# Masked graph attention on one core: one column group for both weight halves, accumulators emptied by ScalarE

## The chip, the core and the metric

One Trainium2 chip, of which the program uses one core. The metric is the device time of one execution in microseconds (us). A step, a tile and a block, as the text uses them, are defined below.

## The reference, cut to what matters

x is 8192 x 128 and adj is an 8192 x 8192 float32 matrix of zeros and ones (about one in five hundred is one). Four heads have 32 features each.

```python
h0 = jnp.maximum(_layernorm(x), 0.0)
h = (h0 @ W).reshape(n, heads, head_dim)
src = jnp.einsum('nhd,d->nh', h, a[:head_dim, 0])
dst = jnp.einsum('nhd,d->nh', h, a[head_dim:, 0])
e = src[:, :, None] + dst.T[None, :, :]
e = jnp.where(e > 0, e, ALPHA * e)
e = jnp.where(adj[:, None, :] > 0, e, NEG_INF)
attn = jax.nn.softmax(e, axis=-1)
out = jnp.einsum('nhm,mhd->nhd', attn, h).reshape(n, heads * head_dim)
return x + layernorm(out) * gamma + beta
```

## The kernel before, in words

**How the attention is written.** The exponential of src_i + dst_j splits into a factor of row i and one of neighbour j, with one pair of factors (called U and V here) for either side of the leaky ReLU's corner. So each neighbour j has, per head, a row of 33 U values and a row of 33 V values (32 features and a one for the denominator). Each is kept as a float16 high half and a float16 low half, so `weights` has per head four groups of 33 columns: U high, V high, U low, V low (132 columns, `WC`). What remains for TensorE is, for each pair of row and neighbour, a mask in fp8: the edges, and per head the edges with a sign that says on which side of the corner they lie. The factors of row i (`coefs`) are multiplied on at the end, the two parts are added, divided by the denominator, normalised and added to x.

**Steps, tiles, blocks.** The rows are treated in 8 blocks of 1024. In a block the kernel goes through the 64 groups of 128 neighbours: a step t = 0 to 511, with k = t mod 64 its number in the block. In a step TensorE works through 8 tiles of 128 rows (`it`), each with a PSUM bank of its own (`acc[it]`), in which it accumulates over the 64 steps.

**TensorE** (`products`, L965 to L988) waits for the masks of the step (L970), and for each tile issues one matmul with the edges as the stationary operand and the U columns of all heads, high and low, as the moving one (L979, 264 columns), then four with a head's mask as the stationary operand and its four groups as the moving one (L984, 132 columns each, 99 for head 3) and one of 33 columns for the last group (L985). A bank takes 512 columns; there are 15 groups of 33 (`FULL`), and the sixteenth is added into the fourteenth. Each matmul loads its own stationary operand. In the first step of a block it first waits until the tile's bank has been emptied (L975), and starts it with two matmuls of 132 columns (L977).

**VectorE** goes through the steps in program order (L799 to L814): the signs of the next step (L718, one head, on odd steps two), on even steps the edges of a unit that comes five units later (L709), then the masks of the step for all four heads (L732). The masks have three buffers (`NMASK`), so L729 waits until TensorE is done with the step three before. After the masks come the leftovers of the block before: in step k = 0 `copy_sums` (L743 to L757), per tile the product of the 15 groups in PSUM with `coefs` into SBUF (L754) and the sum of high and low parts (L740); in k = 1 `add_beta` (L762), and in k = 2 to 9 and 11 to 18 the stages of `finish_rows` (L774 to L791), for half a block each. After the last step all of it runs for the last block.

**ScalarE** makes the signs of the other heads (`signs`, L871 to L881), up to four steps ahead (`DEEP`; L877 waits for the masks of the step four before). **GpSimd** computes the reciprocal standard deviation between two stages (L510 to L513). **SyncE's** queue loads adj (L379), turns the edges with transposing DMAs (L386), loads the sources of a block's signs (L389), and stores the results (L394) at units 12 and 18 of a block (a unit is two steps).

Semaphores: `tile_done` and `masks_used` are counted up by TensorE, `acc_copied` by L754, `parts_added` by L740, `rows_step` chains the stages of `finish_rows`.

Of the kernel before, what the change touches and what calls it, by code (L numbers as in the profile page):

```python
# [9 lines left out]
def bass_gat_preln_kernel(nc, x, adj, W, a, gamma, beta, out):  # L10
# [68 lines left out]
    HI = 4  # L79
    GIB = 4  # L80
# [3 lines left out]
    with ctx:  # L84
# [25 lines left out]
        coefs = sb("coefs", [P, NT, H * 4], fp32)  # L110
# [49 lines left out]
        scaled_sums = sb("scaled_sums", [P, 2, H * 4, HA], fp32)  # L160
# [28 lines left out]
        sums = sums_f.rearrange("p (i h k c) -> p i h k c", h=H, k=2, c=HA)  # L189
        yout = [sums_f[:, q * HB * H * 2 * HA:q * HB * H * 2 * HA + HB * F].rearrange("p (i f) -> p i f", f=F) for q in range(2)]  # L190
# [32 lines left out]
        FULL = H * 4 - 1  # L223
        acc = [bank[i][:, 0:FULL * HA].rearrange("p (m c) -> p m c", c=HA) for i in range(IB)]
# [58 lines left out]
        parts_added = sem("parts_added")  # L283
        spare_clear = sem("spare_clear")
# [68 lines left out]
        def _(sp):  # L353
# [42 lines left out]
            def fast_loads():  # L396

                rows(0)
                for u in range(NADJ):
                    load(u)  # L400
                for u in range(UNITS):
                    b, ub = divmod(u, UB)

                    sp.wait_ge(edges_made, u + 1)
                    if u + NADJ < UNITS:
                        load(u + NADJ)
                    turn(u)
                    if ub == 8:
                        if b + 1 < BLOCKS:
                            sp.wait_ge(hsum_copied, 1)  # L410
                            sp.wait_ge(masks_made, b * NT + 1)
                            rows(b + 1)
                    if ub == 12 and b > 0:
                        store(b - 1, 0)
                    if ub == 18 and b > 0:
                        store(b - 1, 1)
                    if ub == 22:

                        sp.wait_ge(hsum_copied, 1)
# [32 lines left out]
        def _(pool):  # L452
# [13 lines left out]
            nc.gpsimd.memset(scaled_sums[:, :, FULL], 0.0).then_inc(spare_clear, 1)  # L466
# [39 lines left out]
            with pool.If(takes > 0):  # L506

                for b in range(BLOCKS):
                    for q in range(2):
                        pool.wait_ge(rows_step, b * 15 + 1 + q * 7 + 5)  # L510
                        nc.gpsimd.tensor_tensor(row_var, row_mv[:, :, 1], epsc[:, 0:HB], ALU.add).then_inc(var_made, 1)  # L511
                        pool.wait_ge(var_made, b * 2 + q + 1)
                        nc.gpsimd.tensor_tensor(row_rstd, row_var, mhalf[:, 0:HB], ALU.pow).then_inc(rows_step, 1)  # L513
# [7 lines left out]
        def _(dve):  # L521
# [137 lines left out]
            with dve.If(takes > 0):  # L659
# [42 lines left out]
                dve.wait_ge(spare_clear, 1)  # L702
# [33 lines left out]
                def add_parts(b, it):  # L736

                    dve.wait_ge(acc_copied, b * IB + it + 1)
                    parts = scaled_sums[:, it % 2].rearrange("p (h z k) c -> p h z (k c)", z=2, k=2)
                    nc.vector.tensor_tensor(sums[:, it].rearrange("p h k c -> p h (k c)"), parts[:, :, 0], parts[:, :, 1],  # L740
                                            ALU.add).then_inc(parts_added, 1)

                def copy_sums(b):  # L743

                    if b > 0:
                        dve.wait_ge(y_stored, 2 * 16 * b)
                    for it in range(IB):
                        if it < IB - 1:
                            dve.wait_ge(tile_done, b * (IB - 1) + it + 1)
                        else:  # L750
                            dve.wait_ge(masks_used, (b + 1) * NT)
                        if b * IB + it >= 2:
                            dve.wait_ge(parts_added, b * IB + it - 1)
                        nc.vector.tensor_tensor(scaled_sums[:, it % 2, 0:FULL], acc[it], over(coefs[:, b * IB + it, 0:FULL], HA), ALU.mult).then_inc(acc_copied, 1)  # L754
                        if it > 0:
                            add_parts(b, it - 1)
                    add_parts(b, IB - 1)  # L757

# [5 lines left out]
                def finish_rows(b, q, stage):  # L764

                    if stage == 5:
                        return

                    its = slice(q * HB, (q + 1) * HB)
                    dve.wait_ge(rows_step, b * 15 + 1 + q * 7 + stage)  # L770
                    if stage == 0:
                        dve.wait_ge(y_made_half, b * 2 + q)
                        dve.wait_ge(parts_added, b * IB + (q + 1) * HB)
                        last = nc.vector.tensor_tensor(uu, sums[:, its, :, 0], sums[:, its, :, 1], ALU.add)  # L774
                    if stage == 1:
                        last = nc.vector.reciprocal(e0, uu[:, :, :, HD])  # L776
                    if stage == 2:
                        last = nc.vector.tensor_tensor(feat.rearrange("p i (h c) -> p i h c", c=HD), uu[:, :, :, 0:HD], over(e0, HD), ALU.mult)  # L778
                    if stage == 3:
                        for i in range(HB):  # L780
                            last = nc.vector.bn_stats(row_st[:, i], feat[:, i])  # L781
                    if stage == 4:
                        for i in range(HB):
                            last = nc.vector.bn_aggr(row_mv[:, i], row_st[:, i])  # L784
                    if stage == 6:
                        for i in range(HB):
                            last = nc.vector.scalar_tensor_tensor(feat[:, i], feat[:, i], row_mv[:, i, 0:1], gam[:, :], ALU.subtract, ALU.mult)  # L787
                    if stage == 7:
# [10 lines left out]
                for t in range(STEPS):  # L799
# [6 lines left out]
                    if b > 0:  # L806
                        if k == 0:
                            copy_sums(b - 1)
                        if k == 1:
                            add_beta(b - 1)  # L810
                        if 2 <= k < 10:
                            finish_rows(b - 1, 0, k - 2)
                        if 11 <= k < 19:
                            finish_rows(b - 1, 1, k - 11)  # L814
                copy_sums(BLOCKS - 1)
                add_beta(BLOCKS - 1)
                for q in range(2):
                    for stage in range(8):
                        finish_rows(BLOCKS - 1, q, stage)
# [4 lines left out]
        def _(act):  # L824
# [26 lines left out]
            co = coefs[:, :, :].rearrange("p t (h z k) -> p h z k t", z=2, k=2)  # L851
            for z in range(2):
                nc.scalar.activation(co[:, :, z, 0], yv[:, 0], ACT.Exp, scale=1.0 - SLOPE)
                last = nc.scalar.activation(co[:, :, z, 1], yv[:, 1], ACT.Exp, scale=SLOPE - 1.0)
# [8 lines left out]
            with act.If(takes > 0):  # L863
# [18 lines left out]

                act.wait_ge(steep_made, 1)
                for t in range(STEPS):
                    signs(t)
            with act.Else():
# [3 lines left out]
        def _(pe):  # L890
# [61 lines left out]
            with pe.If(takes > 0):  # L952
# [12 lines left out]
                def products(t):  # L965
# [3 lines left out]
                    w = weights[:, k].rearrange("p h m c -> p (h m) c")  # L969
                    pe.wait_ge(masks_made, t + 1)  # L970
                    for it in range(IB):
                        cols = slice(it * P, (it + 1) * P)
                        if k == 0:
                            if b > 0:
                                pe.wait_ge(acc_copied, (b - 1) * IB + it + 1)  # L975
                            for m in range(2):
                                nc.tensor.matmul(acc[it][:, m::4], tiny[:, :], mean_rows[:, :, :], start=m == 0, stop=False,  # L977
                                                 skip_group_check=True)
                        nc.tensor.matmul(acc[it][:, ::2], edge_cols[:, group % 2, j, cols], w[:, 0:4 * H:2], start=False, stop=False,  # L979
                                         skip_group_check=True)  # L980
                        for h in range(H):
                            parts = slice(4 * h, min(4 * h + 4, FULL))
                            mB = maskB[:, t % NMASK, h, cols]
                            last = nc.tensor.matmul(acc[it][:, parts], mB, w[:, parts], start=False, stop=False, skip_group_check=True)  # L984
                        last = nc.tensor.matmul(acc[it][:, FULL - 2], mB, w[:, FULL], start=False, stop=False, skip_group_check=True)  # L985
# [29 lines left out]
```

## Time and profile before

| | us |
|---|---|
| median of 3 runs | 1771.53 (1768.88 to 1774.29) |
| the profiled execution | 1768.23 |
| its span, first to last instruction | 1766.6 |
| TensorE busy | 1601.0 (91%) |
| VectorE busy | 1620.9 (92%) |
| ScalarE busy | 1419.9 (80%) |
| DMA queue 1 | 81.4% of 16 engines' span |

TensorE's matmuls overlap and each row's duration includes its way through the array, so its busy time is not the time in which it streams columns; the distance from one start to the next is what a matmul costs. The granted clock is 1.0 where TensorE runs at 2.4 GHz and 0.5 where it runs at 1.2 GHz.

### The profile page before, as it was taken

The page shows a single profiled execution, that of the slowest core. Times are in us where ns is not written, and L with a number is a line of the kernel's source. Part 1 is how long each engine was busy: PE and PEld are TensorE (multiplying, and loading weights), DVE is VectorE, ACT ScalarE, POOL GpSimd, SP SyncE. Part 2 cuts the span into 40 slices and gives each one's busy share as a digit, 9 for nine tenths or more (in the row PEclk, how much of TensorE's full clock was granted, in tenths as well). Part 3 has the DMA queues.
Part 4 walks back from the last instruction along what each step waited for, and adds up shares of the span by engine and source line. Part 5 has one row for each costly group of instructions (what it writes and reads, how often), then busy time and mean ns, then how long its engine had stood idle before and what let it go on. Part 6 is the DMA issues. An engine that isn't in the chain of part 4 may idle for free. (4 is left out here: it accounts for less than half of the span.)

```text
span 1766.6 us, 55928 instructions
## 1 busy us (share of the span) xinstructions
PE 1601.0 (91%) x25159; PEld 1493.0 (85%) x25159; DVE 1620.9 (92%) x2228; ACT 1419.9 (80%) x1414; POOL 76.9 (4%) x82
## 2 busy tenths in 40 slices
PE   5708999999998999999998999999998999989994
PEld 5707899889997899889997899888997899979994
DVE  6578799999999999999999999999999999999896
ACT  6457789689896898789996799778996899879890
POOL 4000000010000000010000000000000100000000
PEclk9758999999999999999999999999999999999997
DMA  3328999799997999899996989879987989878940
GB/s 100 117 74 245 240 225 244 183 248 240 235 215 181 268 234 233 204 233 242 240 216 183 265 222 232 224 202 242 239 221 197 255 216 236 225 191 210 238 125 14
DMA packets 370864, 369.00 MB, mean 209 GB/s; under 512 B 275520, under 2 KB 300992, under 8 KB 370624
## 3 DMA queue, kind: packets, MB, share of 16 engines
q1 hardware_dynamic: 369584, 364.89, 81.4%
q8 instruction: 198, 3.24, 0.8%
q10 hardware_dynamic: 1040, 0.52, 0.1%
q14 instruction: 42, 0.34, 0.1%
HBM read 293.80 MB, written 4.46 MB: 169 GB/s over the span
## 5 line engine op out<-in xcount | busy, mean ns | idle before, releaser
L984 PE MATMUL psum<-weights,maskB 128*128 128x132 f16 (+1 forms) x16384 | 1513.8, 217 | 0.0
L984 PEld LDWEIGHTS psum<-weights,maskB 128*128 128x128 fp8e4 x16384 | 1265.6, 96 | 93.0
L979 PE MATMUL psum<-weights,edge_cols 128*128 128x264 f16 x4096 | 1145.5, 280 | 51.4 <-DVE maskB L732 50.5
L879 ACT ACTIVATE below<-s_first,steep 128x1024 fp8e4<-128x1024 f32 x640 | 679.6, 1137 | 127.2 <-DVE maskB L732 122.8
L879 ACT ACTIVATE below<-hbig,steep 128x1024 fp8e4<-128x1024 f32 x640 | 679.8, 1137 | 121.6 <-DVE maskB L732 117.0
L985 PE MATMUL psum<-weights,maskB 128*128 128x33 f16 x4096 | 743.7, 182 | 0.0
L732 DVE TENSOR_TENSOR maskB<-below,edge_cols 128x2048 uint16<-128x2048 uint16 x512 | 623.1, 1217 | 78.2 <-PE psum L985 31.7
L979 PEld LDWEIGHTS psum<-weights,edge_cols 128*128 128x128 fp8e4 x4096 | 403.6, 99 | 60.1 <-DVE maskB L732 59.3
L985 PEld LDWEIGHTS psum<-weights,maskB 128*128 128x128 fp8e4 x4096 | 402.6, 98 | 0.0
L709 DVE TENSOR_SCALAR region<-region 128x2048 uint8<-128x2048 f32 x256 | 312.9, 1223 | 10.8 <-DMA region<-in_adj_dram 10.7
L718 DVE TENSOR_SCALAR below<-s_first,negd 128x1024 uint8<-128x1024 f32 x384 | 274.8, 743 | 0.0
L718 DVE TENSOR_SCALAR below<-hbig,negd 128x1024 uint8<-128x1024 f32 x384 | 274.4, 742 | 0.0
L511 POOL TENSOR_TENSOR hbig<-hbig,epsc 128x4 f32<-128x4 f32 x16 | 17.0, 1060 | 1635.9 <-DVE hbig L784 1635.9
L977 PE MATMUL psum<-mean_rows,tiny 128*128 128x132 bf16 x128 | 19.1, 233 | 63.0 <-DVE maskB L732 51.4
L977 PEld LDWEIGHTS psum<-mean_rows,tiny 128*128 128x128 bf16 x128 | 7.9, 99 | 66.7 <-issue 51.6
L754 DVE TENSOR_TENSOR scaled_sums<-psum,coefs 128x495 f32<-128x495 f32 x64 | 42.4, 672 | 14.3 <-PE psum L985 7.7
L868 ACT ACTIVATE weights<-maskB 128x528 f32 x32 | 19.9, 654 | 23.3 <-DVE maskB L671 23.3
L513 POOL TENSOR_TENSOR hbig<-hbig,mhalf 128x4 f32<-128x4 f32 x16 | 38.6, 2411 | 1.3
L917 PE MATMUL psum<-below 128*128 128x128 f32 x128 | 32.1, 344 | 4.1 <-ACT sd L841 4.1
L832 ACT ACTIVATE weights<-weights,below 128x128 f32<-128x128 f32 x64 | 25.3, 487 | 10.2 <-POOL below L484 10.2
L917 PEld LDWEIGHTS psum<-below 128*128 128x128 f32 x128 | 22.0, 215 | 5.5 <-issue 5.5
L740 DVE TENSOR_TENSOR hbig<-scaled_sums 128x264 f32<-128x264 f32 x64 | 26.4, 423 | 0.0
(84 smaller groups left out, 319.4 us busy)
## 6 DMA issues: line engine op xcount, KB each, us to landing
region<-in_adj_dram SPq DMA_DIRECT2D x256, 1024.0 KB, 8.1
s_first<-sd_scratch SPq DMA_DIRECT2D x4, 2048.0 KB, 10.6
hbig<-sd_scratch SPq DMA_DIRECT2D x4, 2048.0 KB, 9.7
edge_cols<-region SPq DMA_TRANSPOSE x256, 7.9
hbig<-in_x_dram SPq DMA_DIRECT2D x8, 512.0 KB, 7.6
out_dram<-hbig SPq DMA_DIRECT2D x16, 256.0 KB, 4.2
weights<-in_x_dram SPq DMA_DIRECT2D x7, 512.0 KB, 7.3
weights<-in_x_dram ACTq DMA_DIRECT2D x1, 512.0 KB, 4.6
```

The source lines that it names most:

```text
L513: nc.gpsimd.tensor_tensor(row_rstd, row_var, mhalf[:, 0:HB], ALU.pow).then_inc(rows_step, 1)
L709: nc.vector.tensor_scalar(rows8[:, u % NROW], adj_in[:, u % NADJ], 0.0, MINUS, ALU.is_gt, ALU.mult).then_inc(edges_made, 1)
L718: last = nc.vector.tensor_scalar(below8[:, t % DEEP, h], s_rows[b % 2][:, h], negd[:, k:k + 1, h], PLUS, ALU.is_lt, ALU.mult)
L732: nc.vector.tensor_tensor(maskB16[:, t % NMASK], below16[:, t % DEEP], cols16[:, group % 2, j].unsqueeze(1).broadcast_to([P, H, BI // 2]), ...
L740: nc.vector.tensor_tensor(sums[:, it].rearrange("p h k c -> p h (k c)"), parts[:, :, 0], parts[:, :, 1], ALU.add).then_inc(parts_added, 1)
L754: nc.vector.tensor_tensor(scaled_sums[:, it % 2, 0:FULL], acc[it], over(coefs[:, b * IB + it, 0:FULL], HA), ALU.mult).then_inc(acc_copied, 1)
L879: last = nc.scalar.activation(below[:, t % DEEP, h], s_rows[b % 2][:, h], ACT.Sigmoid, bias=steep[:, k:k + 1, h], scale=-STEEP, saturate=F ...
L917: nc.tensor.matmul(ph[t // 4][:, (t % 4) * F:(t % 4 + 1) * F], hnT[:, st % 2, t], Wsb, start=True, stop=True)
L977: nc.tensor.matmul(acc[it][:, m::4], tiny[:, :], mean_rows[:, :, :], start=m == 0, stop=False, skip_group_check=True)
L979: nc.tensor.matmul(acc[it][:, ::2], edge_cols[:, group % 2, j, cols], w[:, 0:4 * H:2], start=False, stop=False, skip_group_check=True)
L984: last = nc.tensor.matmul(acc[it][:, parts], mB, w[:, parts], start=False, stop=False, skip_group_check=True)
L985: last = nc.tensor.matmul(acc[it][:, FULL - 2], mB, w[:, FULL], start=False, stop=False, skip_group_check=True)
```

## The change

TensorE: the high and the low half of a group now go into the same 33 columns of PSUM, by two matmuls one after the other. A tile's bank holds 8 groups (264 columns). The edges' matmul of 264 columns becomes two of 132, and each head's four groups become two matmuls of 66 columns; the extra one of 33 columns is gone. ScalarE, after its signs of step k = 3 of the next block, copies the eight banks into `sums` in SBUF; VectorE's `copy_sums` and `add_parts` are gone, and `finish_rows` has a new first stage that multiplies half a block of `sums` (4 tiles, 1056 columns) by `coefs` in SBUF. `add_beta` goes to k = 4, the stages to k = 5 to 13 and 14 to 22, the first store of a block from unit 12 to unit 14.

```diff
-        FULL = H * 4 - 1
-        acc = [bank[i][:, 0:FULL * HA].rearrange("p (m c) -> p m c", c=HA) for i in range(IB)]
+        acc_f = [bank[i][:, 0:H * 2 * HA] for i in range(IB)]
+        acc = [acc_f[i].rearrange("p (h k c) -> p h k c", k=2, c=HA) for i in range(IB)]
@@ sync
-                    if ub == 12 and b > 0:
+                    if ub == 14 and b > 0:
                         store(b - 1, 0)
@@ gpsimd
-            nc.gpsimd.memset(scaled_sums[:, :, FULL], 0.0).then_inc(spare_clear, 1)
@@ vector
-                def copy_sums(b): ...
-                def add_parts(b, it): ...
                     if stage == 0:
                         dve.wait_ge(y_made_half, b * 2 + q)
-                        dve.wait_ge(parts_added, b * IB + (q + 1) * HB)
+                        dve.wait_ge(acc_copied, b * IB + (q + 1) * HB)
+                        last = nc.vector.tensor_tensor(sums_m[:, its], sums_m[:, its],
+                                                       over(coefs[:, b * IB + q * HB:b * IB + (q + 1) * HB], HA), ALU.mult)
+                    if stage == 1:
                         last = nc.vector.tensor_tensor(uu, sums[:, its, :, 0], sums[:, its, :, 1], ALU.add)
...
-                        if k == 0:
-                            copy_sums(b - 1)
-                        if k == 1:
+                        if k == 4:
                             add_beta(b - 1)
-                        if 2 <= k < 10:
-                            finish_rows(b - 1, 0, k - 2)
-                        if 11 <= k < 19:
-                            finish_rows(b - 1, 1, k - 11)
-                copy_sums(BLOCKS - 1)
+                        if 5 <= k < 14:
+                            finish_rows(b - 1, 0, k - 5)
+                        if 14 <= k < 23:
+                            finish_rows(b - 1, 1, k - 14)
@@ scalar
-            for z in range(2):
-                nc.scalar.activation(co[:, :, z, 0], yv[:, 0], ACT.Exp, scale=1.0 - SLOPE)
-                last = nc.scalar.activation(co[:, :, z, 1], yv[:, 1], ACT.Exp, scale=SLOPE - 1.0)
+            nc.scalar.activation(co[:, :, 0], yv[:, 0], ACT.Exp, scale=1.0 - SLOPE)
+            last = nc.scalar.activation(co[:, :, 1], yv[:, 1], ACT.Exp, scale=SLOPE - 1.0)
...
+                def copy_sums(b):
+                    if b > 0:
+                        act.wait_ge(y_stored, 2 * 16 * b)
+                    for it in range(IB):
+                        if it < IB - 1:
+                            act.wait_ge(tile_done, b * (IB - 1) + it + 1)
+                        else:
+                            act.wait_ge(masks_used, (b + 1) * NT)
+                        nc.scalar.activation(sums_t[:, it], acc_f[it], ACT.Copy).then_inc(acc_copied, 1)
                 for t in range(STEPS):
                     signs(t)
+                    if t >= NT and t % NT == FLUSH_K:
+                        copy_sums(t // NT - 1)
+                copy_sums(BLOCKS - 1)
@@ tensor
-                                nc.tensor.matmul(acc[it][:, m::4], tiny[:, :], mean_rows[:, :, :], start=m == 0, stop=False,
+                                nc.tensor.matmul(acc[it][:, :, m], tiny[:, :], mean_rows[:, :, :], start=m == 0, stop=False,
                                                  skip_group_check=True)
-                        nc.tensor.matmul(acc[it][:, ::2], edge_cols[:, group % 2, j, cols], w[:, 0:4 * H:2], start=False, stop=False,
-                                         skip_group_check=True)
+                        for z in range(2):
+                            nc.tensor.matmul(acc[it][:, :, 0], edge_cols[:, group % 2, j, cols], w[:, :, z, 0:HA], start=False, stop=False,
+                                             skip_group_check=True)
                         for h in range(H):
-                            parts = slice(4 * h, min(4 * h + 4, FULL))
-                            mB = maskB[:, t % NMASK, h, cols]
-                            last = nc.tensor.matmul(acc[it][:, parts], mB, w[:, parts], start=False, stop=False, skip_group_check=True)
-                        last = nc.tensor.matmul(acc[it][:, FULL - 2], mB, w[:, FULL], start=False, stop=False, skip_group_check=True)
+                            for z in range(2):
+                                last = nc.tensor.matmul(acc[it][:, h], maskB[:, t % NMASK, h, cols], w[:, h, z], start=False, stop=False,
+                                                        skip_group_check=True)
```

`coefs` shrinks to the 8 factors per tile, `scaled_sums` and two semaphores go, and the counts of `rows_step` follow the new number of stages (GpSimd's step comes after six stages of a half, not five).

## Rows read from the trace of the kernel before

**Rows 1.** The page: busy time by engine, and the granted clock in 40 slices.

```profile
PE 1601.0 (91%) x25159; PEld 1493.0 (85%) x25159; DVE 1620.9 (92%) x2228; ACT 1419.9 (80%) x1414; POOL 76.9 (4%) x82
PEclk9758999999999999999999999999999999999997
```

**Rows 2.** Windows: us, busy per engine (instructions), PEclk, DMA share, GB/s.

```profile
141.00:339.00 198.00, 193.94 (x3091) 181.61 (x3092) 177.21 (x197) 172.50 (x163) 0.00 (x0) 0.97 0.88 228
739.30:938.90 199.60, 192.53 (x3092) 179.14 (x3090) 191.38 (x248) 170.19 (x161) 8.40 (x4) 0.99 0.92 228
820.00:880.00 60.00, 60.00 (x984) 56.38 (x983) 56.48 (x64) 55.34 (x53) 0.00 (x0) 1.00 0.94 228
...
141.00:147.40 6.40, 6.28 (x66) 5.79 (x67) 6.03 (x7) 6.31 (x6) 0.00 (x0) 0.61 1.19 282
```

**Rows 3.** Timeline of TensorE inside a block: start us, us, instruction.

```profile
699.88 0.28 PE L979 MATMUL psum<-weights,edge_cols 128*128 128x264 f16 x1
699.99 0.38 PE L984 MATMUL psum<-weights,maskB 128*128 128x132 f16 x4
700.21 0.18 PE L985 MATMUL psum<-weights,maskB 128*128 128x33 f16 x1
700.24 0.28 PE L979 MATMUL psum<-weights,edge_cols 128*128 128x264 f16 x1
```

**Rows 4.** Timeline of VectorE, first and last of two steps (six instructions) without a wait.

```profile
809.35 0.75 DVE L718 TENSOR_SCALAR below<-hbig,negd 128x1024 uint8<-128x1024 f32 x1
...
814.74 0.75 DVE L718 TENSOR_SCALAR below<-hbig,negd 128x1024 uint8<-128x1024 f32 x1
```

**Rows 5.** Timeline of VectorE where a block ends: first copy, and what follows the copies.

```profile
736.84 1.25 DVE L754 TENSOR_TENSOR scaled_sums<-psum,coefs 128x495 f32<-128x495 f32 x2 [0.38 <-PE psum L985]
...
745.39 0.75 DVE L718 TENSOR_SCALAR below<-hbig,negd 128x1024 uint8<-128x1024 f32 x1
```

**Rows 6.** Groups of VectorE's leftovers in one block, 739.3 to 938.9 us (busy, mean ns).

```profile
L790 DVE SCALAR_TENSOR_TENSOR hbig<-hbig 128x128 f32<-128x128 f32 x8 | 2.3, 346 | 0.0
L787 DVE SCALAR_TENSOR_TENSOR hbig<-hbig,gam 128x128 f32<-128x128 f32 x8 | 2.3, 345 | 0.0
...
L781 DVE BATCH_NORM_STATS2 hbig<-hbig 128x6 f32<-128x128 f32 x8 | 1.7, 280 | 0.0
L774 DVE TENSOR_TENSOR hbig<-hbig 128x528 f32<-128x528 f32 x2 | 1.4, 701 | 0.0
L778 DVE TENSOR_TENSOR hbig<-hbig 128x512 f32<-128x512 f32 x2 | 1.4, 684 | 0.0
L762 DVE TENSOR_TENSOR hbig<-hbig,bet 128x1024 f32<-128x1024 f32 x1 | 1.2, 1221 | 0.0
...
L784 DVE BATCH_NORM_AGGREGATE hbig<-hbig 128x2 f32<-128x6 f32 x8 | 0.7, 157 | 0.0
L776 DVE RECIPROCAL hbig<-hbig 128x16 f32<-128x16 f32 x2 | 0.5, 247 | 0.0
```

**Rows 7.** VectorE's longest wait in the same block: us in total, times, longest us.

```profile
DVE maskB L732 <- DMA edge_cols<-region: 5.1, 3, 2.5
```

**Rows 8.** Timeline of TensorE just after the clock's rise in the first block.

```profile
147.25 0.28 PE L979 MATMUL psum<-weights,edge_cols 128*128 128x264 f16 x1
...
147.62 0.28 PE L979 MATMUL psum<-weights,edge_cols 128*128 128x264 f16 x1
```

**Rows 9.** Groups of ScalarE: its reads of PSUM.

```profile
L839 ACT ACTIVATE hbig<-psum 128x512 f32<-128x512 f32 x16 | 8.7, 596 | 18.7 <-PE psum L918 18.7
L841 ACT ACTIVATE sd<-psum 128x64 f32<-128x64 f32 x8 | 1.8, 230 | 0.0
```

**Rows 10.** Timeline of the end: last matmul, and the first addition of either half.

```profile
1742.45 0.18 PE L985 MATMUL psum<-weights,maskB 128*128 128x33 f16 x1
...
1749.96 0.71 DVE L774 TENSOR_TENSOR hbig<-hbig 128x528 f32<-128x528 f32 x1
...
1756.81 0.71 DVE L774 TENSOR_TENSOR hbig<-hbig 128x528 f32<-128x528 f32 x1
```

More of the change, by code:

```diff
@@ L79, in bass_gat_preln_kernel @@
     HI = 4
+    FLUSH_K = 3
     GIB = 4
@@ L109, in bass_gat_preln_kernel @@
         negd = sb("negd", [P, NT, H], fp32)
-        coefs = sb("coefs", [P, NT, H * 4], fp32)
+        coefs = sb("coefs", [P, NT, H * 2], fp32)
         ident = sb("ident", [P, P], fp32)
@@ L159, in bass_gat_preln_kernel @@
         expV = ex[:, NT * H:2 * NT * H].rearrange("p (t h) -> p t h", h=H)
-        scaled_sums = sb("scaled_sums", [P, 2, H * 4, HA], fp32)
         def ln_buffers(region, at):
@@ L189, in bass_gat_preln_kernel @@
         sums = sums_f.rearrange("p (i h k c) -> p i h k c", h=H, k=2, c=HA)
+        sums_t = sums_f.rearrange("p (i m) -> p i m", i=IB)
+        sums_m = sums_f.rearrange("p (i m c) -> p i m c", i=IB, c=HA)
         yout = [sums_f[:, q * HB * H * 2 * HA:q * HB * H * 2 * HA + HB * F].rearrange("p (i f) -> p i f", f=F) for q in range(2)]
@@ L282, in bass_gat_preln_kernel @@
         tile_done = sem("tile_done")
-        parts_added = sem("parts_added")
-        spare_clear = sem("spare_clear")
         acc_copied = sem("acc_copied")
@@ L509, in _ @@
                     for q in range(2):
-                        pool.wait_ge(rows_step, b * 15 + 1 + q * 7 + 5)
+                        pool.wait_ge(rows_step, b * 17 + 1 + q * 8 + 6)
                         nc.gpsimd.tensor_tensor(row_var, row_mv[:, :, 1], epsc[:, 0:HB], ALU.add).then_inc(var_made, 1)
@@ L700, in _ @@
                 dve.wait_ge(sd_stored, 16)
-                dve.wait_ge(spare_clear, 1)
                 def edges(u):
@@ L734, in masks @@
                                             ALU.bitwise_and).then_inc(masks_made, 1)
[L736 to L757, printed above, removed]
                 def add_beta(b):
@@ L764, in finish_rows @@
                 def finish_rows(b, q, stage):
-                    if stage == 5:
+                    its = slice(q * HB, (q + 1) * HB)
+                    if stage == 6:
                         return
-                    its = slice(q * HB, (q + 1) * HB)
-                    dve.wait_ge(rows_step, b * 15 + 1 + q * 7 + stage)
+                    dve.wait_ge(rows_step, b * 17 + 1 + q * 8 + stage)
                     if stage == 0:
                         dve.wait_ge(y_made_half, b * 2 + q)
-                        dve.wait_ge(parts_added, b * IB + (q + 1) * HB)
+                        dve.wait_ge(acc_copied, b * IB + (q + 1) * HB)
+                        last = nc.vector.tensor_tensor(sums_m[:, its], sums_m[:, its],
+                                                       over(coefs[:, b * IB + q * HB:b * IB + (q + 1) * HB], HA), ALU.mult)
+                    if stage == 1:
                         last = nc.vector.tensor_tensor(uu, sums[:, its, :, 0], sums[:, its, :, 1], ALU.add)
-                    if stage == 1:
+                    if stage == 2:
                         last = nc.vector.reciprocal(e0, uu[:, :, :, HD])
-                    if stage == 2:
+                    if stage == 3:
                         last = nc.vector.tensor_tensor(feat.rearrange("p i (h c) -> p i h c", c=HD), uu[:, :, :, 0:HD], over(e0, HD), ALU.mult)
-                    if stage == 3:
+                    if stage == 4:
                         for i in range(HB):
                             last = nc.vector.bn_stats(row_st[:, i], feat[:, i])
-                    if stage == 4:
+                    if stage == 5:
                         for i in range(HB):
                             last = nc.vector.bn_aggr(row_mv[:, i], row_st[:, i])
-                    if stage == 6:
+                    if stage == 7:
                         for i in range(HB):
                             last = nc.vector.scalar_tensor_tensor(feat[:, i], feat[:, i], row_mv[:, i, 0:1], gam[:, :], ALU.subtract, ALU.mult)
-                    if stage == 7:
+                    if stage == 8:
                         for i in range(HB):
@@ L806, in _ @@
                     if b > 0:
-                        if k == 0:
-                            copy_sums(b - 1)
-                        if k == 1:
+                        if k == 4:
                             add_beta(b - 1)
-                        if 2 <= k < 10:
-                            finish_rows(b - 1, 0, k - 2)
-                        if 11 <= k < 19:
-                            finish_rows(b - 1, 1, k - 11)
-                copy_sums(BLOCKS - 1)
+                        if 5 <= k < 14:
+                            finish_rows(b - 1, 0, k - 5)
+                        if 14 <= k < 23:
+                            finish_rows(b - 1, 1, k - 14)
                 add_beta(BLOCKS - 1)
                 for q in range(2):
-                    for stage in range(8):
+                    for stage in range(9):
                         finish_rows(BLOCKS - 1, q, stage)
@@ L850, in _ @@
             act.wait_ge(y_made, 1)
-            co = coefs[:, :, :].rearrange("p t (h z k) -> p h z k t", z=2, k=2)
-            for z in range(2):
-                nc.scalar.activation(co[:, :, z, 0], yv[:, 0], ACT.Exp, scale=1.0 - SLOPE)
-                last = nc.scalar.activation(co[:, :, z, 1], yv[:, 1], ACT.Exp, scale=SLOPE - 1.0)
+            co = coefs[:, :, :].rearrange("p t (h k) -> p h k t", k=2)
+            nc.scalar.activation(co[:, :, 0], yv[:, 0], ACT.Exp, scale=1.0 - SLOPE)
+            last = nc.scalar.activation(co[:, :, 1], yv[:, 1], ACT.Exp, scale=SLOPE - 1.0)
             last.then_inc(coefs_made, 1)
@@ L968, in products @@
                     group, j = divmod(t, GJ)
-                    w = weights[:, k].rearrange("p h m c -> p (h m) c")
+                    w = weights_all[:, k].rearrange("p h (z m) -> p h z m", z=2)
                     pe.wait_ge(masks_made, t + 1)
```

## The prediction, made before the changed kernel ran

> **What bounds the kernel now.** First the page: TensorE is busy 91% of the time, VectorE 92%, and the clock is at its upper level, 2.4 GHz, nearly throughout [rows 1]. Two engines that close cannot be ranked by a mean, so I read by stages. The windows [rows 2] say that a block takes 199.6 us and that VectorE is busy in 191.4 of them. Inside the block, from 820 to 880 us, it is the other engine: TensorE is busy for 60.00 of 60 us, with 984 matmuls, 61.0 ns each, while VectorE has 3.5 us to spare.
>
> So a tile of six matmuls takes 0.366 us on TensorE and a step 2.928, and the timeline says where it goes [rows 3]. A tile holds 264 + 3 x 132 + 99 + 33 = 792 columns, 330 ns at 2.4 GHz; 36 ns, 6 for each matmul, are no columns. They are not spread evenly: the 264 columns take 110 ns by themselves and 0.11 to 0.12 in the trace, the four of L984 (495 columns, 206 ns) take 0.22, so 3.5 ns over for each, and the 33 columns of L985 (14 ns) take 0.03.
>
> VectorE needs 5.39 us for two steps (809.35 to 814.74, [rows 4]), 2.695 for one, 172.5 for 64. Its leftovers of a block are 8.6 us of copies (736.84 to 745.39, [rows 5]) and `finish_rows` with `add_beta`: the eight groups of [rows 6] sum to 11.5 us, and since an instruction starts some 0.08 us before the one ahead of it ends (the copies of [rows 5] show it: 1.25 us for two of 672 ns), 15 handovers take 1.2 of that away, 10.3 us. With the 5.1 us in which it waited for the turned edges [rows 7] that makes 196.5 of 199.6. So **a block is VectorE's work**, although TensorE sets the pace in the middle of it: VectorE falls behind in the first twenty steps, and TensorE waits for masks there.
>
> **The change, part by part.**
>
> *TensorE.* The columns stay at 792, the matmuls go from 6 to 10 a tile: two of 132 and eight of 66. No row has 66 columns. From below: no matmul of the loop follows another by less than the 0.03 us of L985 [rows 3], and 132 columns with 2 ns over take 57, so 2 x 57 + 8 x 30 = 354 ns. From above: the whole surplus of the 264 columns, up to 8 ns, on each, 2 x 63 + 8 x 35.5 = 410. With L984's 3.5 ns it is 2 x 58.5 + 8 x 31 = 365; with the mean of 6 it is 390. I take 58.5 and 32: near L984, the row of like form, with 1 ns added because 66 columns (27.5 ns) leave the next stationary operand hardly more time to load than L985 takes. That is a **tile of 373 ns, a step of 2.984 us**, 0.056 more than now, 29 us of TensorE over 512 steps.
>
> The two matmuls of L977 stay: 16 of 132 columns at 58.5 ns, 0.94 us in a block's first step.
>
> The Trainium skill (TensorE: Matmul & The Clock Gate, Back-to-back issue gap) gives a sustained spacing of about 81 ns for pairs of weight load and matmul at N = 128; by it today's step could not be as short as it is. The trace does not agree: four such pairs pass in 0.22 us here.
>
> *VectorE.* The copies go: 8.6 us, and the 0.38 us of waiting before them [rows 5]. The scaling comes back in SBUF, twice 1056 columns: 528 take 0.70 and 1024 take 1.22 [rows 6], so 1.25 each and 2.4 for both, less the handovers. VectorE's work is then 172.5 + 10.3 + 2.4 = 185.2 us a block, 190.3 with the same waits.
>
> *ScalarE.* Eight copies of 264 columns: 64 columns of PSUM take 0.230 us and 512 take 0.596 [rows 9], so 0.39 each, 3.1 us a block, on an engine that is 80% busy [rows 1]. In its program they stand behind the signs of step 67 (k = 3) and wait for TensorE's last step of the block. VectorE may make the masks of step 68 only when TensorE has finished step 65, two steps later, 6.9 us; ScalarE's three signs for it are done 4 us after that last step (1.1 us each, by the window's 55.34 us for 53, [rows 2]). So the copies cost nothing, and their cover is the four steps of `below`; without it they cost up to 3.1 us a block, 22 in all. A reload of the function table on either side, should the copy need one, would hide in the same place. A copy (0.39) is about as quick as a tile (0.37), so each bank is free long before TensorE comes round to it, where now it follows VectorE's 1.1 us per tile.
>
> *What is late next.* From k = 4 to 22 VectorE has 19 x 2.695 + 12.7 = 63.9 us of work, TensorE 19 x 2.984 = 56.7. Three mask buffers let VectorE be two steps ahead, less the mask in the making, 5.9 - 1.2 = 4.7 us. TensorE starves for 63.9 - 56.7 - 4.7 = 2.5 us. A block is 64 x 2.984 + 0.94 + 2.5 = **194.4 us**.
>
> *SyncE, GpSimd, setup.* The first store waits for a stage that ends in k = 13, and unit 14 comes with step 18, so nothing queued behind it is held up. GpSimd has the same two instructions per half. The setup loses a memset and two activations that lie beside loads; I give them nothing, and at most 2 us.
>
> *The end.* The last matmul ends at 1742.6, the span 24 us later [rows 10]. Afterwards `add_beta` is done before that point, the fourth copy 1.1 us before it, each half takes 6.85 (1749.96 to 1756.81) + 1.3 us, and the 2.9 us of the last store follow: 16.3 + 2.9 - 1.1 = 18.1.
>
> *The sum.* The 141.0 us of setup stay. The first block has no leftovers and took 198.0 us [rows 2]: 198.0 + 64 x 0.056 = 201.6. Seven blocks of 194.4 are 1360.8. With 18.1 the span is 1721.5; the profiled execution is 1.6 over its span, so **1723 us**, against 1768.2 now, 2.6% less. The median of the runs before is 3.3 us above the profiled one; I add nothing for that. What a measurement can tell from no change is 0.3%, 5 us.
>
> **The rivals.**
>
> *A, small matmuls cost more (slower).* The place is the eight matmuls of 66 columns, where a stationary operand must be loaded about every 30 ns and the second matmul adds into columns that the first has just written. Set equal to today's span the same sum gives a step of 3.10 us, a tile of 387 ns: it decides from 5.7 ns over the columns per matmul. With today's mean of 6 the kernel takes 1775 us, with the upper bound of 410 ns 1857. For it speaks that mean; against it, that a good part of the mean belongs to the short L985 and the long L979.
>
> *B, issue bounds.* The 61.0 ns per matmul could be the rate at which instructions reach the array. Ten then cost 610 ns a tile, and the kernel 2680 us. Against it: with the clock at its lower level (share 0.61 in the first 6.4 us, [rows 2]) matmuls ran slower than that and instructions could pile up, yet a tile right after the rise takes 0.37 us [rows 8], as later ones do, and L985 is followed after 0.03 us. The Trainium skill has such a rule (same page, Wait — 56ns, not 53.3ns?): about 62 ns of sequencer time per matmul where hardware decode is off, and a floor of about 25 ns in any case. The short spacings speak against the first; the mean of 61.0 is what keeps it alive.
>
> *C, the transfers hold it.* The DMA engines' share is 0.92 in the block and 0.94 in its middle [rows 2], some 186 us of work. If they can't pass 0.94 and VectorE's waits for edges grow, a block stays at 198 us: 1748.
>
> *D, small matmuls are cheap.* At 354 ns a step is 2.83 us and VectorE bounds the block at 190.3, TensorE the first one at 192: 1685.
>
> **How the numbers follow.** The forecast has 0.45, A 0.27, B 0.03, C 0.12, D 0.13. Faster are D, C and nearly all of the forecast, 0.63; slower are B and nearly all of A, 0.29; between lie their edges, 0.08. The range goes from 1682 (D) to 1820 (most of A) and leaves out B, A's upper end and what may lie below D. The forecast's own range is 1705 to 1755.
>
> **What would show it.** Ten matmuls a tile, those of 66 columns about 32 ns apart, a tile in 0.373 us inside a block; no wait of TensorE on a copy; ScalarE's copies at 0.39 us; VectorE's scaling at 1.25 us, 16 times; blocks of 194 us, with TensorE waiting for masks only up to k = 23; 18 us at the end. I am wrong if a tile takes over 387 ns, or if a block stays near 200 us while TensorE has room.

## The result, and the profile after

The changed kernel takes 2004.2 us (median of 4 runs, 1996.9 to 2012.4) where the kernel before took 1770.2 in the same comparison: 13.3% slower, ratio 1.133, 95% interval 1.130 to 1.136. The forecast was 1723. The profiled execution has a span of 2009.6 us.

The page of the changed kernel, first by engine, then its DMA queue of instructions, then three groups (busy, mean ns | idle before, what ended it):

```profile
PE 1671.2 (83%) x41543; PEld 1648.2 (82%) x41543; DVE 1592.4 (79%) x2116; ACT 1447.2 (72%) x1476; POOL 80.3 (4%) x81
...
q8 instruction: 326, 5.34, 1.1%
...
L971 PE MATMUL psum<-weights,maskB 128*128 128x66 f16 x32768 | 1591.1, 195 | 178.9 <-issue 178.9
...
L967 PE MATMUL psum<-weights,edge_cols 128*128 128x132 f16 x8192 | 1177.8, 225 | 62.8 <-issue 62.8
...
L730 DVE TENSOR_TENSOR maskB<-below,edge_cols 128x2048 uint16<-128x2048 uint16 x512 | 625.6, 1222 | 346.7 <-PE psum L971 321.8 <-DMA edge_cols<-region 15.4 <-issue 8.9
```

Against [rows 1], both engines are less busy than before, TensorE 83% and VectorE 79%. VectorE now waits 321.8 us for TensorE, and TensorE idles 241.7 us for "issue": nothing that the profile records as a semaphore, a tile or an engine. Before, no matmul of the main loop was held up for that reason.

The waits, with count and longest in us:

```profile
DVE maskB L730 <- PE psum L971: 321.8, 258, 4.3
...
PE psum L971 <- issue: 178.9, 126, 3.5
PE psum L967 <- issue: 62.8, 43, 3.1
```

So they are 169 pauses, up to 3.5 us. TensorE's timeline shows where one lies, and that the tiles between are as they should be:

```profile
606.49 0.28 PE L967 MATMUL psum<-weights,edge_cols 128*128 128x132 f16 x2
606.61 0.41 PE L971 MATMUL psum<-weights,maskB 128*128 128x66 f16 x8
606.86 0.28 PE L967 MATMUL psum<-weights,edge_cols 128*128 128x132 f16 x2
606.98 0.23 PE L971 MATMUL psum<-weights,maskB 128*128 128x66 f16 x2
608.46 0.35 PE L971 MATMUL psum<-weights,maskB 128*128 128x66 f16 x6 [1.25 <-issue]
```

A tile takes 0.37 us (606.49 to 606.86; the median of all 4096 tiles is 0.375), against 0.366 in [rows 3]. The pause falls in the middle of a tile, between the two matmuls of the first head and those of the second, where the program waits for nothing: the masks of all four heads are waited for once a step.

**Where the pauses lie.** I took from the trace every start of TensorE that comes over 0.2 us after the one before, after 160 us: 168 of them, 274 us in all. From one to the next it is 128 matmuls in 102 cases, 384 in 41, 512 in 11 and 256 in 7 (of 167). 128 matmuls with their 128 weight loads are 256 instructions, and queue 8 carried 326 transfers of 16 KB each: the 41543 matmuls and as many weight loads of the page are nearly 325 times 256. (In the kernel before, 25159 of each are nearly 197 times 256, and it had 198 transfers.) Between 600 and 637 us, boundaries of such blocks beside the transfers (starts and landings in us, from the same trace):

```
last matmul of a block   next starts   transfer of queue 8 before it
607.01                   608.46        606.07 to 607.15
613.19                   615.23        612.76 to 613.85
619.95                   (no pause)    616.38 to 617.52
625.12                   (no pause)    620.13 to 621.09
629.89                   631.43        628.79 to 629.97
636.22                   637.38        635.02 to 636.11
```

Of the 150 pauses over 0.9 us, eight in ten end 1.25 to 1.55 us after such a transfer has landed. A block now lasts 12.8 tiles, 4.8 us, where it lasted 21.3 tiles, 7.8 us, before. That is **theory 1: TensorE runs out of instructions**, since the next block of 256 is not there when the last is used up. Theory 1a, in what follows, adds a reason: the transfer that brings the block waits behind the kernel's own transfers.

The Trainium skill (Runtime: NRT & Kernel Launch, Instruction fetch mechanics) describes this refill in 16 KiB blocks of 256 instructions, and calls the cost of crossing a boundary mostly hidden. The trace agrees with the size of the blocks; hidden they are in the kernel before, and not in this one.

The rest of the change did what it should. ScalarE's copy and VectorE's scaling, and windows of one block and of the end:

```profile
L865 ACT ACTIVATE hbig<-psum 128x264 f32<-128x264 f32 x64 | 23.7, 391 | 52.0 <-PE psum L971 52.0
...
L748 DVE TENSOR_TENSOR hbig<-hbig,coefs 128x1056 f32<-128x1056 f32 x16 | 20.0, 1251 | 5.7 <-ACT hbig L865 5.6
```

```profile
863.10:1085.90 222.80, 198.82 (x5139) 196.61 (x5136) 187.74 (x234) 173.04 (x169) 8.40 (x4) 0.98 0.81 205
1991.10:2009.60 18.50, 0.22 (x7) 0.10 (x4) 12.16 (x40) 0.65 (x2) 2.42 (x4) 0.64 0.10 31
```

The block takes 222.8 us where [rows 2] had 199.6, and it is among the shortest (222.8 to 242.7 from one block's first matmul to the next's); the end takes 18.5 where [rows 10] had 24.

### The profile page after: what moved, and what is told of

Read it like the earlier page. It is cut to its first block and busy times, and to the rows that moved or that the text cites. A ratio compares the mean times of both kernels' runs of the same rounds, so it can differ in the third digit from the quotient of the medians.

```text
span 2009.6 us, 88589 instructions
## 1 busy us (share of the span) xinstructions
PE 1671.2 (83%) x41543; PEld 1648.2 (82%) x41543; DVE 1592.4 (79%) x2116; ACT 1447.2 (72%) x1476; POOL 80.3 (4%) x81
## 5 line engine op out<-in xcount | busy, mean ns | idle before, releaser
L971 PE MATMUL psum<-weights,maskB 128*128 128x66 f16 x32768 | 1591.1, 195 | 178.9 <-issue 178.9
L971 PEld LDWEIGHTS psum<-weights,maskB 128*128 128x128 fp8e4 x32768 | 1461.2, 99 | 211.3 <-issue 211.3
L967 PE MATMUL psum<-weights,edge_cols 128*128 128x132 f16 x8192 | 1177.8, 225 | 62.8 <-issue 62.8
L730 DVE TENSOR_TENSOR maskB<-below,edge_cols 128x2048 uint16<-128x2048 uint16 x512 | 625.6, 1222 | 346.7 <-PE psum L971 321.8
L967 PEld LDWEIGHTS psum<-weights,edge_cols 128*128 128x128 fp8e4 x8192 | 534.4, 98 | 50.7 <-issue 50.7
L964 PE MATMUL psum<-mean_rows,tiny 128*128 128x132 bf16 x128 | 18.5, 228 | 52.3 <-DVE maskB L730 52.3
L865 ACT ACTIVATE hbig<-psum 128x264 f32<-128x264 f32 x64 | 23.7, 391 | 52.0 <-PE psum L971 52.0
L512 POOL TENSOR_TENSOR hbig<-hbig,mhalf 128x4 f32<-128x4 f32 x16 | 44.2, 2764 | 1.3
L748 DVE TENSOR_TENSOR hbig<-hbig,coefs 128x1056 f32<-128x1056 f32 x16 | 20.0, 1251 | 5.7 <-ACT hbig L865 5.6
L670 DVE TENSOR_TENSOR maskB<-hbig,edge_cols 128x528 f32 x32 | 20.5, 702 | 4.2 <-DVE weights L677 3.8
L813 ACT ACTIVATE hbig<-psum 128x512 f32<-128x512 f32 x16 | 8.7, 595 | 20.7 <-PE psum L905 20.7
```

Source lines behind the costliest of these rows:

```text
L670: nc.vector.tensor_tensor(xw[2 * q + k], haug[:, bass.ds(g * WG, WG)], ex[:, bass.ds(g * WG, WG), :].unsqueeze(3).broadcast_to([P, WG, H, ...
L730: nc.vector.tensor_tensor(maskB16[:, t % NMASK], below16[:, t % DEEP], cols16[:, group % 2, j].unsqueeze(1).broadcast_to([P, H, BI // 2]), ...
L865: nc.scalar.activation(sums_t[:, it], acc_f[it], ACT.Copy).then_inc(acc_copied, 1)
L964: nc.tensor.matmul(acc[it][:, :, m], tiny[:, :], mean_rows[:, :, :], start=m == 0, stop=False, skip_group_check=True)
L967: nc.tensor.matmul(acc[it][:, :, 0], edge_cols[:, group % 2, j, cols], w[:, :, z, 0:HA], start=False, stop=False, skip_group_check=True)
L971: last = nc.tensor.matmul(acc[it][:, h], maskB[:, t % NMASK, h, cols], w[:, h, z], start=False, stop=False, skip_group_check=True)
```

## The experiments

**One part alone, then the other.** In `pe_alone` TensorE is as in the changed kernel, and VectorE empties the banks as before, with one multiplication a tile:

```diff
-    nc.vector.tensor_tensor(scaled_sums[:, it % 2, 0:FULL], acc[it], over(coefs[:, b * IB + it, 0:FULL], HA), ALU.mult)
-    if it > 0:
-        add_parts(b, it - 1)
+    nc.vector.tensor_tensor(sums_m[:, it], acc_m[it], over(coefs[:, b * IB + it], HA), ALU.mult)
```

> The changed TensorE part alone (ten matmuls a tile, both halves into the same columns); VectorE empties and scales the banks as before, without the addition. Theory 1 (pauses of TensorE at every 128th matmul, where a new run of 256 instructions begins): the pauses stay, some 170 of 1.2 to 2.8 us, and the kernel takes 1990 to 2030 us. Rival (the loss comes with the copies by ScalarE or the moved stages): it is back near 1770.

Measured: 2005.1 us, ratio 1.133 (1.130 to 1.135), and the same pauses:

```profile
PE psum L968 <- issue: 171.3, 119, 3.2
PE psum L964 <- issue: 52.5, 39, 2.7
```

The whole loss is TensorE's part. It also shows that moving the copies to ScalarE brings nothing beside it: 2005 and 2004 us. VectorE waits 285 us for TensorE here, so its work is not what bounds this kernel.

In `copy_alone` TensorE's six matmuls and fifteen groups stay. A float32 copy of all fifteen groups would take 15.8 KB of a partition, and `scaled_sums` gives back 4.2, so ScalarE writes the low halves as float16 and VectorE adds them in a stage of its own:

```diff
+    nc.scalar.activation(sums_t[:, it, 0:3], three[it][:, :, 0], ACT.Copy)
+    nc.scalar.activation(low[:, 0:3], three[it][:, :, 1], ACT.Copy)
+    nc.scalar.activation(sums_t[:, it, 3], bank[it][:, 12 * HA:14 * HA], ACT.Copy)
+    nc.scalar.activation(low[:, 3, 0:HA], bank[it][:, 14 * HA:15 * HA], ACT.Copy).then_inc(acc_copied, 1)
@@ finish_rows
+    if stage == 0: ... nc.vector.tensor_tensor(sums_m[:, its], sums_m[:, its], low16[:, its], ALU.add)
```

> The other part alone: TensorE's six matmuls a tile as before, ScalarE copies the banks (high halves in float32, low halves in float16), VectorE adds, scales and finishes half a block at a time. Theory 1: no pauses of over 1 us at every 128th matmul, and the copies' gain of the prediction shows, some 5 us a block less the extra addition: 1725 to 1745 us. Rival (ScalarE's copies cost masks): 1770 or more.

Measured: 1733.2 us, ratio 0.979 (0.977 to 0.981). TensorE has no idle time by issue in the loop; blocks take 194.6 to 197.4 us. The other part of the change is worth 37 us by itself.

**The number of instructions, not where they write.** `split1` to `split4` are the kernel before with the matmul of one to four heads in two, in their own columns:

```diff
+    halves = [parts]
+    if h < 4:   # 1, 2, 3 in the others
+        halves = [slice(4 * h, 4 * h + 2), slice(4 * h + 2, parts.stop)]
+    for part in halves:
+        last = nc.tensor.matmul(acc[it][:, part], mB, w[:, part], start=False, stop=False, skip_group_check=True)
```

> The kernel before with each head's matmul in two, ten matmuls a tile, but no column is written twice in a row apart from the one of before; nothing else is changed. Theory 1 (number of instructions): the same pauses at every 128th matmul, 2000 to 2040 us. Rival (adding into the columns that the matmul just before wrote holds TensorE up): no pauses, a tile of 0.37 to 0.38 us, under 1830 us.

> The kernel before with one head's matmul in two: 7 matmuls, 14 instructions a tile, so 256 instructions last 256 / 14 x 0.37 = 6.8 us. Theory 1a (a new run of 256 instructions is ready some 6.2 to 6.8 us after the last one began, when its transfer is held up): hardly a pause, 1775 to 1800 us. A cost in proportion to the matmuls added (a quarter of what four heads cost) would give 1843.

> Two heads in two: 8 matmuls, 16 instructions a tile, 256 last 5.9 us. Theory 1a: pauses appear at some of the blocks' boundaries, 0.5 to 1 us each, 1800 to 1880 us. A cost in proportion would give 1916.

> Three heads in two: 9 matmuls, 18 instructions a tile, 256 last 5.3 us. Between two heads (1836 us) and four (2062 us); by theory 1a nearer to four, since from here on nearly each late transfer costs its whole lateness: 1920 to 1980 us.

The idle time put down to issue is the sum over the loop's lines of each profile's waits; a block of 256 instructions lasts 256 by the instructions a tile, times the tile:

```
matmuls a tile      6 (before)  7        8        9        10 (split4)  10 (changed)
time, us            1770        1791.8   1835.9   1942.1   2061.6       2004.2
ratio                           1.013    1.039    1.095    1.163        1.133
tile, median, us    0.367       0.373    0.380    0.384    0.394        0.375
a block lasts, us   7.8         6.8      6.1      5.5      5.0          4.8
idle by issue, us   0           2        29       123      181          242
```

The waits of `split4`:

```profile
DVE maskB L732 <- PE psum L989: 307.6, 231, 4.1
...
PE psum L988 <- issue: 138.1, 122, 2.8
```

The rival of columns written twice in a row falls: `split4` writes its own columns and pauses all the same. The row also separates two costs. A tile grows by 4 to 10 ns with each matmul added, which is all of `split1`'s 22 us (6 ns x 4096 tiles is 25). The pauses begin where a block lasts about 6 us and then grow faster than the count. `split2` and `split3` came out as expected (1800 to 1880, 1920 to 1980), and not in proportion (1916 for `split2`). `split4` lies above its range of 2000 to 2040: its tile is 19 ns longer than the changed kernel's with as many matmuls. The distances between starts in its trace (medians) show where: its two matmuls of 33 columns in a row are followed after 29 and 26 ns, 55 together, where the changed kernel has one of 66 columns, followed after 33; the edges' one matmul of 264 columns takes 118, their two of 132 take 120.

**What makes the blocks late.** All but the first loads of adj, or all but the first transposes, are replaced by a few bytes under the same semaphores:

```diff
+    if u < NADJ: ... the load as it was
+    else:
+        sp.dma_start(adj_in[:, u % NADJ, 0:1, 0:64], adj_v[b, ub // GR, ub % GR][:, 0:1, 0:64])
@@ turn
+    if group < 2: ... the transpose as it was
+    else:
+        sp.dma_start(cols16[:, group % 2, 0, g * P:g * P + 32], rows16[:, u % NROW, 0:32])
```

> The changed kernel with nearly no transfers in the loop: all but the first three loads of adj move 64 numbers a partition in one row, and all but the first eight transposes of edges a few bytes; so the masks are wrong from the second group on. Theory 1a (instruction blocks come late because their transfer waits behind the kernel's own): the pauses shrink to under 0.3 us or go, and the kernel takes 1690 to 1730 us. Theory 1b (the blocks come late whatever else is moved): pauses as in the changed kernel, over 1950 us.

> The changed kernel with the loads of adj reduced to a few bytes, the transposes as they are. If it is the loads (1 MB each) that hold up the instruction transfers, the pauses go and it takes about 1715 to 1740 us; if it is the transposes, they stay, over 1900.

> The changed kernel with the transposes reduced to a few bytes from the ninth on, the loads as they are. If it is the transposes that hold up the instruction transfers, about 1715 to 1740 us; if it is the loads, over 1900; if both, between.

> The kernel before with the light loads and transposes. Theory 1a: it has no pauses, so it gains only what VectorE waited for edges, about 5 us a block: 1725 to 1760 us, no more. If light transfers speed TensorE up in another way than by instruction blocks, it falls as far as the changed kernel did, by more than 10%.

```
                           time, us   ratio (95%)              idle by issue, us
changed                    2004.2     1.133 (1.130 to 1.136)   242
light transposes           1832.7     1.039 (1.036 to 1.042)    90
light loads                1722.0     0.973 (0.971 to 0.975)    14
both light                 1714.7     0.968 (0.966 to 0.971)     9
kernel before, both light  1748.4     0.987 (0.984 to 0.989)     0
```

The windows of the kernel with both light, 100 us inside a block and the whole block:

```profile
600.00:700.00 100.00, 100.00 (x2678) 100.00 (x2675) 93.25 (x104) 91.10 (x87) 0.00 (x0) 1.00 0.09 19
522.70:719.40 196.70, 194.23 (x5142) 194.11 (x5139) 186.71 (x234) 172.56 (x169) 8.40 (x4) 0.99 0.11 26
```

and the same 100 us in the changed kernel:

```profile
600.00:700.00 100.00, 83.27 (x2120) 81.98 (x2117) 83.91 (x120) 74.66 (x76) 8.40 (x4) 0.98 0.85 216
```

With the DMA share at 0.09 instead of 0.85, TensorE does 2678 matmuls in the time of 2120 and does not pause in these 100 us; in the whole loop 7 pauses are left, up to 2.5 us, so they did not all go or shrink under 0.3. The pauses go with the kernel's own traffic: mostly with the 1 MB loads, which alone keep 90 us of them, while the transposes alone keep 14; the two together keep 242, more than their sum. Light loads came out as expected for the loads as the cause (1715 to 1740); light transposes came out between its two values, 1740 and 1900, which it gave for both as the cause. The transfers of instructions take as long in either case (1.08 and 1.12 us each); what changes is when they start. Their distance has a mean of 4.85 us and lies between 4.3 and 5.3 in eight cases of ten with both light, and between 3.6 and 8.1 in the changed kernel. Set beside the block boundaries (every 128th matmul), a transfer starts 0.1 us after TensorE begins a block with both light (median; 0.6 or more in one case of ten), and 3.2 us after it in the changed kernel (4.5 or more in one of ten). Add 1.1 us for the transfer and the 1.4 from its landing to the next matmul, and an estimate follows: in a block of 4.8 us, a transfer that starts over 2.3 us late makes a pause. The control holds: the kernel before, with the same light traffic, gains 1.3%, and the changed one 14%. But its gain is not the 5 us a block of the expectation: of 19.8 us between the spans, 6.9 are in the setup, 6.4 in the first block and 6.6 in all the rest. Whether the transfers of instructions wait for a ring, for one of the 16 DMA engines or for the memory, these runs do not separate.

**A version that beats both.** `copy_alone` still has TensorE waiting for masks, 35 us in all. First the stages were spread over every second step, with the stores at units 19 and 28 instead of 14 and 18 and the load of x at 29 instead of 22:

```diff
-    if 5 <= k < 15:
-        finish_rows(b - 1, 0, k - 5)
-    if 15 <= k < 25:
-        finish_rows(b - 1, 1, k - 15)
+    if k % 2 and 5 <= k < 25:
+        finish_rows(b - 1, 0, (k - 5) // 2)
+    if k % 2 and 25 <= k < 45:
+        finish_rows(b - 1, 1, (k - 25) // 2)
```

> The run with the copies alone, and the stages of finish_rows in every second step (k = 5 to 43) instead of every step; the stores and the load of x go to later units. VectorE then needs 38 x 2.695 + 15.1 = 117.5 us where TensorE needs 38 x 2.93 = 111.3, and is 4.7 us ahead: TensorE starves 1.5 us a block instead of 5.5. If masks are what TensorE still waits for in a block, 1700 to 1712 us; if another cause holds it, no less than 1730.

Measured: 1728.2 us, ratio 0.976 (0.974 to 0.978), 5 us better than `copy_alone` and well off the 1700 to 1712 expected. VectorE's timeline says why:

```profile
582.97 1.23 DVE L735 TENSOR_TENSOR maskB<-below,edge_cols 128x2048 uint16<-128x2048 uint16 x1 [4.43 <-issue]
```

and so does SyncE's queue:

```profile
557.66 0.54 SPq L393 DMA_DIRECT2D hbig<-sd_scratch  x1
...
558.86 7.15 SPq L390 DMA_TRANSPOSE edge_cols<-region  x1
...
566.68 4.50 SPq L390 DMA_TRANSPOSE edge_cols<-region  x1
```

The lead that VectorE had kept was lost mostly at one place, step 16 of a block, where the mask needs the edges of a new group: in seven of the eight blocks TensorE's first tile of step 16 begins 2.9 to 5.8 us after the tile before it. In the queue ahead of their transposes stands the load of 2 MB that unit 8 issues (L393). So that load was moved:

```diff
-    if ub == 8:
+    if ub == 23:
```

> As the run with the stages spread out, and the 2 MB load of the next block's sign sources goes from unit 8, where three transposes of the next group stand behind it in SyncE's queue, to unit 23, behind the last transpose of a group. If the one long wait of VectorE for turned edges that is left in a block (4 us near step 16) comes from that load, it goes: 1695 to 1710 us. If the transposes are late for another reason, 1725 or more.

Measured: **1690.9 us**, ratio 0.954 (0.953 to 0.956), 80 us under the kernel before. Its blocks take 190.3 to 190.7 us, no block has the gap at step 16, and TensorE's wait for masks in the loop has gone from 35 in `copy_alone` to 6:

```profile
PE psum L981 <- DVE maskB L735: 5.9, 15, 0.5
```

## Why the prediction was wrong

*What bounds the kernel.* Right in part. `copy_alone` took work from VectorE and gained 37 us. But the sum of 196.5 us counted 5.1 of waiting for turned edges, and those bounded nothing: in the kernel before with both transfers light the same block (724.7 to 924.3 us) has no such wait, VectorE waits 5.4 us for TensorE instead, and the block still takes 199.6. TensorE waits 5.0 us for masks there, and 5.3 in the block of [rows 2], all or nearly all in the first 60 us; after them TensorE sets the pace. What I did not see was the third thing near its limit, the supply of instructions. The page had it, in a line on DMA queues that I passed over (transfers, MB, share of 16 engines' span):

```profile
q8 instruction: 198, 3.24, 0.8%
```

That is 16 KB at a time, and by [rows 2] TensorE uses up 16 KB in 7.8 us (128 matmuls of 61.0 ns); the change made it 4.8.

*TensorE, the spacing.* Right. 66 columns follow each other after 32 ns (the median) and a tile takes 0.375 us, where 0.373 was forecast between 354 and 410. So the sign of being wrong that the prediction set, a tile over 387 ns, does not show in the median; only the mean of all tiles, pauses included, is above it, at 451. **The step that failed** is the one after it, "a tile of 373 ns, a step of 2.984 us": it made eight tiles a step, and a step a part of the sum, as if only the array had a say. Two thirds more instructions need a block every 4.8 us, and under this kernel's traffic they don't come so fast. That term was missing, not mis-sized: the profile puts 241.7 us of idle time down to it, and without the traffic the changed kernel took 1714.7 us, with all but one of its blocks at 195.0 to 195.2, that one at 196.7 (194.4 forecast for all but the first) and its end at 18.4 (18.1). That its span of 1713.4 comes within 8 us of the forecast 1721.5 is in part luck: the light traffic also shortened the setup (132.4 us for 141.0) and the first block (195.2 for 201.6), while the other blocks were longer than forecast, although the 2.5 us of waiting for masks in each is nearly absent (5.4 us in the whole loop).

*Rival B* was nearest in name, and I dismissed it with the right rows for the wrong question. The tile after the clock's rise and the short spacings show that instructions pass quickly once they are there; they say nothing of how they get there. It was priced as a rate of 61 ns a matmul, 2680 us, and had 0.03.

*Rival A* gave the sign and not the cause: small matmuls did cost more, but not between themselves. A reader who takes 13% as a spacing would find 0.42 us a tile; the trace has 0.375.

*Rival C*, that the kernel's transfers can't pass a share of 0.94, falls: `rows_late` does blocks of 190.3 us with as many bytes, and its DMA share from 820 to 880 us is 1.05. The 186 us of work that priced it would be 184 by its own row (0.92 of 199.6). Transfers did hold the changed kernel up, but through its instructions, not its data.

*VectorE, ScalarE, what is late next, the end.* Copies of 0.391 us (0.39), scalings of 1.251 (1.25, 16 times), no wait of TensorE for a copy, 18.5 us at the end. They did not set the time of this kernel. The loop's first matmul came at 142.8 us instead of 141.1.

*Size.* Changed against both light: 2009.6 - 1713.4 = 296 us by the spans. 10 are in the setup (132.4 us there), 255 are distances over 0.2 us between starts (274 against 19). The last 31 are about what the lower clock costs, worked out from the trace and not separated by a run: after 160 us and up to the last matmul the changed kernel is granted 1.2 GHz for 85 us in 24 stretches, where 1224 matmuls are followed after 66 ns on average instead of 38, 35 us more in all; with both light it is one stretch of 3.4 us, 1.5 us more.

## What to carry to other kernels

Count an engine's instructions beside its work: TensorE at a weight load and a matmul every 37 ns used up 256 instructions in under 5 us here, and with the DMA engines some 80% busy the next 256 often took over 6, so that splitting matmuls without a column more cost 13 to 16%. A pause with no releaser that recurs after a fixed number of instructions is the sign of it, and the count of instruction transfers on the page gives the time that a block lasts (7.8 us before the change; pauses set in at 6.8 to 6.1). A queue that serves several consumers is a schedule of its own: one line that moved a 2 MB load behind the transposes it had blocked brought 37 us.

## What was not expected of the hardware

Pauses in a straight run of instructions, at about half of the some 317 block boundaries of the loop (eight in ten are distances of 0.9 to 2.5 us between two starts), whose end mostly follows the landing of a 16 KB transfer by 1.25 to 1.55 us. They depend on the load traffic more than on the transposes. And pauses this short come with a lower clock: just ahead of each of the 24 stretches at 1.2 GHz in the changed kernel stands a distance of 2.05 to 3.7 us between two starts, and ahead of the one with both transfers light a distance of 2.7.
